# Opening of a linear-attention layer: order and banks of the first sequence's key transposes and state sums

**Profile.** The page is one execution under the profiler, slowest core; times in us unless marked ns, Lnnn a source line. Parts: engine busy times, 40 slices in busy tenths (PEclk is TensorE's granted clock), DMA queues, the critical chain, the costliest instruction groups (busy, mean ns, idle before and its releaser), DMA issues.

```text
span 1088.4 us, 25234 instructions
## 1 busy us (share of the span) xinstructions
PE 1076.2 (99%) x9778; PEld 648.2 (60%) x9778; DVE 766.6 (70%) x1342; ACT 453.4 (42%) x807; POOL 202.8 (19%) x450
## 2 busy tenths in 40 slices
PE   8899999999999999999999999999999999999998
PEld 5556556565565655656566565655656556565654
DVE  5867678586776767767676775867858677676753
ACT  3751815417153271623617145171541715327131
POOL 2311302122030210302103021120212203021011
PEclk8999999999999999999999999999999999999999
DMA  7111202112021220212103022120211202120010
GB/s 237 41 54 36 77 14 55 41 43 68 14 58 39 53 58 23 54 39 53 53 24 87 5 53 53 34 77 14 58 39 43 67 14 58 39 58 14 10 30 20
DMA packets 90656, 51.88 MB, mean 48 GB/s; under 512 B 63120, under 2 KB 81808, under 8 KB 90640
## 3 DMA queue, kind: packets, MB, share of 16 engines
q1 hardware_dynamic: 89104, 49.70, 16.7%
q0 software_dynamic: 528, 1.05, 0.3%
q10 hardware_dynamic: 1008, 0.92, 0.3%
HBM read 28.45 MB, written 8.39 MB: 34 GB/s over the span
## 4 chain that ended last, share of the span: by engine, by line
PE 95%; DVE 2%; DMA 1%; issue 0%; POOL 0%; ACT 0%; ACTq 0%; POOLq 0%; DVEq 0%
PE ffn_ps L523 41%; PE ffn_ps L537 10%; PE att_ps L485 6%; PE s_ps L507 5%; PE ffn_ps L507 5%; PE att_ps L382 5%; PE att_ps L496 5%; PE s_ps L369 5%; PE att_ps L360 4%; PE s_ps L412 4%; PE att_ps L479 2%; PE s_ps L418 1%; PE att_ps L457 1%; PE att_ps L440 1%; PE att_ps L441 1%
## 5 line engine op out<-in xcount | busy, mean ns | idle before, releaser
L523 PE MATMUL ffn_ps<-h,w 128*128 128x512 f16 x2048 | 467.6, 379 | 0.0
L523 PEld LDWEIGHTS ffn_ps<-h,w 128*128 128x128 f16 x2048 | 193.0, 98 | 230.4 <-issue 14.8
L1007 DVE SCALAR_TENSOR_TENSOR h<-ffn_ps,h 128x512 f16<-128x512 f32 x190 | 125.9, 676 | 131.5 <-ACT h L771 131.5
L771 ACT ACTIVATE h<-ffn_ps 128x512 f16<-128x512 f32 x190 | 108.7, 589 | 222.7 <-PE ffn_ps L523 222.7
L753 ACT ACTIVATE x1p<-x,c 128x256 f16<-128x256 f32 x64 | 32.5, 508 | 304.9 <-DVE x L992 304.9
L950 DVE TENSOR_TENSOR s_sb<-s_ps,causal 128x1024 f32<-128x1024 f32 x120 | 143.8, 1219 | 17.5 <-PE s_ps L418 17.5
L1205 POOL TENSOR_TENSOR rs<-mv,consts 128x1 f32<-128x1 f32 x64 | 12.7, 199 | 620.8 <-DVE mv L978 620.8
L537 PE MATMUL ffn_ps<-w,h 128*128 128x256 f16 x1024 | 114.5, 273 | 0.0
L956 DVE RECIPROCAL den<-den 128x256 f32<-128x256 f32 x60 | 104.7, 1745 | 7.0 <-ACT den L743 7.0
L537 PEld LDWEIGHTS ffn_ps<-w,h 128*128 128x128 f16 x1024 | 99.7, 98 | 14.2 <-DVE h L1007 0.2
L962 DVE TENSOR_TENSOR attn<-att_ps,den 128x256 f32<-128x256 f32 x60 | 25.5, 425 | 70.6 <-PE att_ps L485 70.6
(11 more groups left out here) (115 smaller groups left out, 1345.6 us busy)
## 6 DMA issues: line engine op xcount, KB each, us to landing
xw_sb<-x_w_dram SPq DMA_DIRECT2D x16, 512.0 KB, 4.6
x_sb<-x_dram SPq DMA_DIRECT2D x64, 128.0 KB, 2.0
out_dram<-y SPq DMA_DIRECT2D x64, 128.0 KB, 1.7
xt_sb<-x_t_dram SPq DMA_DIRECT2D x30, 256.0 KB, 2.9
h<-k_dram SPq DMA_DIRECT2D x1, 1024.0 KB, 10.7
h<-k_dram POOLq DMA_DIRECT2D x1, 1024.0 KB, 8.4
x1t<-x1p SPq DMA_TRANSPOSE x64, 2.6
xt_sb<-x_t_dram ACTq DMA_DIRECT2D x2, 256.0 KB, 3.5
```

The lines of the kernel that those rows point to most:

```text
L523: mm = pe.matmul(ps[:], w1[:, d, m * P:(m + 1) * P], h1[:, h, d, :], start=(d == 0 and h == 0), stop=(d == FT - 1 and h == 1))
L771: act.activation(to[:, 0, m, :], of, ACT.Relu).then_inc(high_ready.sem, 1)
L1007: dve.scalar_tensor_tensor(out=to[:, 1, m, :], in0=of, scalar=0.0, in1=to[:, 0, m, :], op0=ALU.max, op1=ALU.subtract).then_inc(low_ready.s ...
```

**Starting point.**

| what | value |
|---|---|
| time, median of 3 runs | 1092.25 us (1090.89 to 1589.2) |
| the profiled execution, its own time | 1090.21 us |
| its span in the profile | 1088.4 us |
| granted TensorE clock, mean | 0.997 |
| TensorE busy, share of the span | 1076.2 us, 99% |
| VectorE busy | 766.6 us, 70% |
| ScalarE busy | 453.4 us, 42% |
| GpSimd busy | 202.8 us, 19% |
| chain that ended last, share of TensorE | 95% |

**Computes.**

```python
qf, kf = softplus(q) + 1e-6, softplus(k) + 1e-6      # per head, q = x Wq^T, k = x Wk^T, v = x Wv^T
# for every token t of a sequence:
kv = kv + outer(kt, vt);  z = z + kt
out_t = (qt @ kv) / (qt . z + 1e-6)
x = layernorm(x + out @ Wo^T)
h = s0 * concat([x, -x]) @ sign(k0);  h = relu(h) * 2
h = s1 * h @ sign(k1);                h = relu(h) * 2
x = layernorm(x + s2 * h @ sign(k2))
```

**Patch.** On TensorE the opening calls `turn_k` directly behind the value projection, into the two `ffn_ps` banks, where it stood behind the denominators and used `att_ps[0]` and `ffn_ps[1]`. The denominators are written to `att_ps[0]` where they were in `ffn_ps[0]`. `sum_kv` goes between the two calls of `few_denominators`, and `spread(0)` behind the scores of chunk 1. `turn_k` gets its own waits for the keys and the constants, and `few_denominators(0)` one for the values' copies. On ScalarE the copies stay where they are in the order and read the new banks. VectorE's and GpSimd's programs are unchanged.

```diff
-        few_ps = ffn_ps[0][:, 0:C * G * P // DH].rearrange("p (g c h) -> p g c h", c=C, g=G)
+        few_ps = att_ps[0][:, 0:C * G * P // DH].rearrange("p (g c h) -> p g c h", c=C, g=G)
         open_rden = ffn_ps[1][:, 0:G * P].rearrange("p (g t) -> p g t", g=G)
         open_kv = ffn_ps[0][:, 0:KV * 2 * DH].rearrange("p (c g e) -> p c g e", c=C - 1, g=G)
...
             def turn_k(ps, chunks):
+                pe.wait_ge(feat.sem, feat.at(0, G))
+                pe.wait_ge(const_in, CONST_IN)
                 for i, c in enumerate(chunks):
...
                 project_v(0, 0)
                 project_v(0, 1)
+                turn_k(ffn_ps[1], (0, 1))
+                turn_k(ffn_ps[0], (2,))
                 pe.wait_ge(feat.sem, feat.at(0, 2 * G))
                 pe.wait_ge(q_split.sem, q_split.at(0, 2 * G))
                 full_scores(0).then_inc(open_full, 1)
+                pe.wait_ge(v_ready.sem, v_ready.at(0, C))
                 few_denominators(0)
+                pe.wait_ge(k_kept, C - 1)
+                sum_kv(open_kv)
                 few_denominators(1)
-                pe.wait_ge(v_ready.sem, v_ready.at(0, 2))
-                turn_k(att_ps[0], (0, 1))
-                turn_k(ffn_ps[1], (2,))
                 opening_weigh(0)
-                pe.wait_ge(k_kept, C - 1)
-                pe.wait_ge(few_ready, 1)
-                sum_kv(open_kv)
-                spread(0)
                 opening_scores(1)
                 pe.wait_ge(wo_in, 16)
+                spread(0)
                 project_out(0, 0)
...
                 act.wait_ge(kt_full, 1)
-                copy_k(att_ps[0], (0, 1))
+                copy_k(ffn_ps[1], (0, 1))
                 act.wait_ge(kt_full, 2)
-                copy_k(ffn_ps[1], (2,))
+                copy_k(ffn_ps[0], (2,))
```

**Outcome.** Run time stayed within half a per cent, down by 0.2%.

The changed kernel took 1088.21 us (median of 19 executions, 1087.04 to 1089.98); 19 executions of the kernel before took 1090.36 us (1087.91 to 1093.49, and one of 1589.2 that the ratio leaves out as a slow run). The ratio is 0.998 with a 95% interval of 0.9973 to 0.9987: about 2.2 us faster, real and small. The profiled execution took 1087.05 us, the fastest but one of the 19, with a span of 1085.2 us.

A forecast was written before the change was run, and what follows sets the result against it. An engine-to-engine chain was taken to bound the first 45 us, TensorE's matmuls the time from about 50 us. Terms: -2.61 - 1.01 + 0.45 + 0.9 - 0.9 - 0.85 = -4.0 us; from about 1091.5, likeliest 1087.8 us, range 1086.3 to 1091.4.

The forecast's parts named there:

- 0.7 would remain if it fell as before: Opening, clock falling as before: sums delay the denominators by about 1.0 us, scores cost 1.9, only 0.7 us remain saved.
- the saving of the opening reaches the end whole: After the opening: whatever it saves should reach the end whole, since the loop behind it is the same work.
- the key turn fits the idle stretch and leaves the chain: TensorE, 15.5 to 17.0 us: the turn takes 1.3 us at full clock, ends near 16.8; 2.61 us leave the chain.
- the delay of the second denominators by the sums: Opening: state sums placed before the second denominators push these back by some 0.45 us.
- the scores ahead of the spread: Opening: scores of chunk 1 now precede the spread, 0.62 us plus an estimated 0.3, so 0.9 us added.
- the clock would stay up, worth some 3.3 of the 4.0 us: Opening, from 19.3 us: TensorE's clock stays high, six in ten; denominators lose 0.9 us, the weighing 0.85.
- the idle stretch ahead of the fall brings the fall: TensorE, 15.5 to 17.0 us: filling the gap before the clock's fall makes a high clock likelier, six in ten.
- The starting level: Whole kernel before the change: about 1091.5 us, with a median of 1092.25 and other executions of 1090.2 and 1090.9.

**Why the prediction came out in its range, and which steps of it failed.**

The change moved the key turn into an idle stretch of TensorE, and the sums and the spread to other places; it was forecast to save 4.0 us, 3.3 of them because TensorE's clock would no longer fall to half in the opening while 0.7 would remain if it fell as before. It saved 2.2 us (1090.36 to 1088.21). The main cause is the clock: two matmuls that nobody reads, put into the idle stretch of the kernel before with no work moved, took it from 1089.67 to 1087.10 us. The new order by itself is worth 0.87 us where two profiled executions with the clock held are compared.

- **That the saving of the opening reaches the end whole** held: from GpSimd's first cut of scores to the end both profiled executions, of the kernel before and of the changed one, take 1059.4 us.
- **That the key turn fits the idle stretch and leaves the chain** held but for some 0.2 us. It took 1.43 us there (forecast 1.3) and put the first scores at 17.62 us, 0.37 us after VectorE had split the queries (17.25), where they had started 0.15 us after in the kernel before. With the clock held in both orders, the opening from the end of the value projection to GpSimd's first cut is 10.49 us in the old order (with unread matmuls in the waits) and 9.62 us in the new one: 0.87 us for the whole new order. Of the forecast's terms, the delay of the second denominators by the sums was 0.33 us (0.45 forecast) and the scores ahead of the spread 0.97 (0.9). The spread starts 0.4 us later with the sums and the scores moved ahead of it (7.26 against 6.85 us behind the value projection), and the turn moved alone measured 1086.42 us where the whole change measured 1088.21, in different sets of runs, with overlapping ratios to the kernel before, 0.9972 [0.9962, 0.9982] and 0.998 [0.9973, 0.9987].
- **That the clock would stay up, worth some 3.3 of the 4.0 us**, was the step that was wrong in kind, though the clock is the main cause. In the profiled execution it stayed up and was worth 2.98 us. With the two unread matmuls alone the ratio is 0.9978, as much as the change's 0.998. But the forecast treated the clock as one outcome of the kernel, and it is one of each execution: of 19 executions of the changed kernel 10 kept a mean clock of 0.999 or more, with a median of 1087.7 us, and 9 did not, with 1088.8 us. Of 66 of the kernel before none kept it, though six lost less of it, at 0.998 and 1088.0 to 1088.2 us. The 4.0 us was sized between a disturbed execution and an undisturbed one. The mixture explains only part of what is missing: the ten undisturbed executions themselves lie 2.7 us below the median before, and not 4.0, and the nine others lie 1.6 us below it, where 0.7 was forecast for a fallen clock. Why the one is less and the other more is not shown. The Trainium skill, "TensorE: Matmul & The Clock Gate", Part 1, says that the monitor behind the gate runs freely and isn't reset when a kernel starts, and so the point at which the clock rises differs from run to run. The start of these executions agrees, as told at the end; that the fall differs from one to the next for the same reason fits, and no run shows it.
- **That the idle stretch ahead of the fall brings the fall**, the reason given for a held clock at a chance of six in ten, was wrong as a sole cause. With the change made but the stretch left open 7 of 11 executions kept the clock. With the stretch open, the old order, and only the denominators' matmuls given 128 columns in place of 8, 7 of 11 did. In that run the wider matmuls also closed a wait of 0.4 us, so the two are not told apart. With stretch and that wait both filled by unread matmuls in the old order, 8 of 9 did, against 5 of 7 with the stretch alone. So the idle stretch and what follows it both matter; how they combine was not shown, and which way one execution goes isn't settled by the program alone.
- **The starting level**, taken as 1091.5 us from three executions, was 1.1 us too high: 1090.36 over 19. The forecast gain from there to 1087.8 us, 3.7 us, was 1.5 us too large. The two errors cancelled, and by that luck 1087.8 us lies so near 1088.21. The sum itself does not give that figure: 1091.5 less 4.0 is 1087.5, and weighing the 4.0 and the 0.7 us by their chances gives 1088.8.
- **Not foreseen and not settled**: in two of eight traces of experiments TensorE halted for 1.07 and 1.37 us in the middle of the scores of chunk 1, waiting for nothing that the profile shows, and those scores took 2.33 and 2.82 us in place of 0.97. Both executions held the clock and began these scores earliest, at 21.43 and 22.18 us; the next with the clock held, at 22.48 and 22.55 us, had none. Executions of the changed kernel like these would explain why its median with the clock kept, 1087.7 us, is no better than the 1087.2 us of the old order with three unread matmuls in its waits, though its order is 0.87 us shorter. They would also explain why leaving the idle stretch open costs 1.46 us between two traces with the clock held and 0.4 us between the medians of such executions (1088.1 and 1087.7 us). That was not shown: only one execution of the changed kernel has a trace, without such a halt. Nor was it seen where in the opening the clock falls in the executions of the changed kernel that lose it.

**What to carry to other kernels.**

Where a trace shows TensorE at half clock in a part with waits and thin matmuls, price the half clock apart from the work moved: putting unread matmuls into its waits, with the order kept, and timing several executions of that tells how much of a reordering's gain may be clock. Read the mean clock of every execution before trusting one profile for differences of a few microseconds, and size the gain as a mixture over executions. Moving real work into the wait was perhaps a little better here than filling it (1086.42 against 1087.10 us on one chip, with overlapping intervals), and each further move in the same change should be measured alone.

**What the runs showed of the hardware that was not expected.**

- The granted clock of the first stretch reads 1.00 in every profile, but the matmuls say otherwise. The seven f16 ones of 512 columns that open the kernel take 3.17 us, 0.45 each, where sixteen such ones later take 3.45 us, 0.22 each. The first eight f32 ones (L556, L558) took 3.43 us in one execution and 4.84 in another, and 3.43 to 4.97 us over all traces. So TensorE starts at its lower level, 1.2 GHz, and rises at a point that differs from execution to execution, which makes these eight up to 1.5 us longer; the 0.66 us that the changed kernel's profiled execution was behind at the value projection came from there. The same page of the Trainium skill (Part 1) says that the throttled state is the default and activity releases it, which agrees.
- At a held clock, matmuls with the same 128x128 f32 weights cost 0.99 us for eight of 8 columns and 1.93 us for eight of 128 columns read with a repeated stride: 0.12 and 0.24 us each.
- A fall, once come, lasted from 19.3 to about 26.1 us in the kernel before and from 21 to about 24.5 us with the turn moved alone, though TensorE was busy nearly all the time in both.
